# A four-layer transformer kernel: the first attention's norm statistics in parts of four tiles, a quarter of its scores left out, and the first routing spread between shared products

## The edit

- The weights of the first attention are loaded ahead of `x`.
- Statistics (now `bn_stats` and then `bn_aggr`), the addition of epsilon and the power are made for four tiles at a time, the first four ahead of the attention and the other 28 between its first steps. VectorE's part of the attention is written out instead of looped.
- The lower-left quarter of each 256 x 256 score matrix is not computed: it is set once to the masked value, the two halves change places in the buffer, and the mask runs over the other three quarters.
- The second norm's statistics and powers are made in parts of four tiles inside the attention. The normalised rows go straight to their final buffer `xf`, ScalarE copies the transposed tiles out of PSUM to `xfT`, and the router reads those; the GpSimd copy and the VectorE copy are gone.
- The routing is cut into pieces, which VectorE runs after the first eleven shared products; the count on TensorE goes from the second to the sixth product. The ALiBi strips are made after products 16 to 31.

```diff
+        sp.dma_start(wqkv[:], t["L0_attn_W"]).then_inc(w_in, 16)
         for c in range(XC):
             n = NT // XC
             sp.dma_start(x[:, n * c:n * c + n, :], x_dram[:, n * c:n * c + n, :]).then_inc(x_in[c], 16)
...
-        nc.gpsimd.affine_select(out=keep[:], in_=keep[:], compare_op=ALU.is_ge, fill=0.0, base=0,
-                                pattern=[[-P, QT], [1, SEQ]], channel_multiplier=-1).then_inc(const_done, 1)
+        nc.gpsimd.affine_select(out=keep[:], in_=keep[:], compare_op=ALU.is_ge, fill=0.0, base=-P,
+                                pattern=[[P, QT], [1, SEQ]], channel_multiplier=-1).then_inc(const_done, 1)
...
         def rsqrt(n):
 
+            lo = PART_TILES * (n % STATS_PARTS)
+            r4 = rstd[:, lo:lo + PART_TILES]
             pool.wait_ge(var_done, n + 1)
-            nc.gpsimd.tensor_tensor(rstd[:], var[:], minus_half[:], ALU.pow).then_inc(rstd_done, 1)
+            nc.gpsimd.tensor_scalar(r4, mean_var[:, lo:lo + PART_TILES, 1], LN_EPS, None, ALU.add).then_inc(eps_done, 1)
+            pool.wait_ge(eps_done, n + 1)
+            nc.gpsimd.tensor_tensor(r4, r4, minus_half[:, 0:PART_TILES], ALU.pow).then_inc(rstd_done, 1)
 
...
-        def keep_rows(g, p):
-            wait_apart(pool, (h4_done, g + 1))
-            nc.gpsimd.tensor_copy(xf[:, bass.ds(GT * g, GT), :], h4[:, p]).then_inc(xf_done, 1)
-        pipelined(pool, keep_rows, NG, 0)
...
-        dve.wait_ge(rstd_done, 1)
-        dve.wait_ge(const_done, 2)
-        dve.wait_ge(alibi_done, 1)
-        for i in reversed(range(NH)):
-            last = nc.vector.tensor_scalar(alibi[:, i, :], alibi[:, 0, :], SLOPES[i], MAX_BIAS, ALU.mult, ALU.min)
+        def part_stats(k):
+            dve.wait_ge(x_in[k * PART_TILES // (NT // XC)], 16)
+            tiles = range(PART_TILES * k, PART_TILES * k + PART_TILES)
+            for i in tiles:
+                last = nc.vector.bn_stats(stats[:, i, :], x[:, i, :])
+            last.then_inc(parts_read, 1)
+            dve.wait_ge(parts_read, k + 1)
+            for i in tiles:
+                last = nc.vector.bn_aggr(mean_var[:, i, :], stats[:, i, :])
+            last.then_inc(var_done, 1)
+        for q in range(2):
+            nc.vector.memset(scores[:, q, 0, 0:P], -NEG)
 
...
+                if c % 2 == 1:
+                    dve.wait_ge(stats_done, QT * (c + 1))
+                    dve.wait_ge(var_done, STATS_PARTS + c // 2)
+                    for i in range(QT * (c - 1), QT * (c + 1)):
+                        last = nc.vector.bn_aggr(mean_var[:, i, :], stats[:, i, :])
+                    last.then_inc(var_done, 1)
...
-                nc.vector.scalar_tensor_tensor(out=scores[:, q], in0=bank[3 + q][:].rearrange("p (u k) -> p u k", u=QT),
-                                               scalar=float(D) ** -0.5, in1=keep[:], op0=ALU.mult,
+                raw, masked = (v[:].rearrange("p u k -> p (u k)")[:, P:QT * SEQ] for v in (scores[:, q], zeros_masked))
+                nc.vector.scalar_tensor_tensor(out=raw, in0=bank[3 + q][:, P:QT * SEQ], scalar=float(D) ** -0.5,
+                                               in1=keep[:].rearrange("p u k -> p (u k)")[:, P:QT * SEQ], op0=ALU.mult,
                                                op1=ALU.mult).then_inc(s_read, 1)
                 dve.wait_ge(s_read, c + 1)
-                nc.vector.tensor_scalar(zeros_masked[:], scores[:, q], 0.0, NEG, ALU.is_equal,
-                                        ALU.mult).then_inc(mask_a, 1)
+                nc.vector.tensor_scalar(masked, raw, 0.0, NEG, ALU.is_equal, ALU.mult).then_inc(mask_a, 1)
                 wait_apart(dve, (mask_a, c + 1))
                 for u in range(QT):
-                    last = nc.vector.tensor_tensor_reduce(scores[:, q, u, :], scores[:, q, u, :], zeros_masked[:, u, :],
-                                                          -1.0, 3e38, ALU.add, ALU.min, negmax[:, q, u:u + 1])
+                    first = P * u
+                    last = nc.vector.tensor_tensor_reduce(scores[:, q, 1 - u, first:SEQ], scores[:, q, 1 - u, first:SEQ],
+                                                          zeros_masked[:, 1 - u, first:SEQ], -1.0, -NEG if u else 3e38,
+                                                          ALU.add, ALU.min, negmax[:, q, u:u + 1])
...
+        def norm4(g):
+            dve.wait_ge(rstd_done, STATS_PARTS + g + 1)
+            for i in range(GT * g, GT * g + GT):
+                last = nc.vector.tensor_scalar(xf[:, i, :], x[:, i, :], mean_var[:, i, 0:1],
+                                               rstd[:, i:i + 1], ALU.subtract, ALU.mult)
+            last.then_inc(h4_done, 1)
+        part_stats(0)
+        for b in range(BATCH + 3):
+            step(b, b % 2)
+            for k in range(1, STATS_PARTS):
+                if k // 2 == b:
+                    part_stats(k)
+            if b >= BATCH:
+                norm4(b - BATCH)
+        for g in range(3, NG):
+            norm4(g)
+        dve.wait_ge(rstd_done, 2 * STATS_PARTS)
+        link(nc.vector.tensor_tensor(ln_tmp[:], mean_var[:, :, 1], rstd[:], ALU.mult))
+        link(nc.vector.tensor_tensor(ln_tmp[:], ln_tmp[:], rstd[:], ALU.mult))
+        nc.vector.tensor_scalar(r_rms, ln_tmp[:], RMS_EPS, None, ALU.add).then_inc(ms_done, 1)
...
+        def route_logits():
+            dve.wait_ge(router_mm, NG)
+            dve.wait_ge(rms_done, 1)
+            dve.wait_ge(const_done, 3)
+            link(nc.vector.tensor_tensor(logits, bank[6][:, 0:256].rearrange("p (t e) -> p t e", e=E0),
+                                         r_rms.unsqueeze(2).to_broadcast([P, NT, E0]), ALU.mult))
+            highest(logits, rs[1])
...
+        def route_first():
+            first_of(rs[0], oh[:, 0])
+            link(nc.vector.scalar_tensor_tensor(out=rest, in0=oh[:, 0], scalar=-BIG, in1=logits, op0=ALU.mult, op1=ALU.add))
+            dve.wait_ge(gate_mm, 1)
+            nc.vector.tensor_tensor(bo[:], bank[7][:, P:2 * P], bo[:], ALU.add)
+            nc.vector.tensor_copy(w_gate[:], bank[7][:, 0:E1]).then_inc(gate_done, 1)
+        def route_second():
+            first_of(rs[2], oh[:, 1])
+            nc.vector.tensor_tensor(rs[4], rs[3], rs[1], ALU.subtract).then_inc(d12_done, 1)
+            nc.vector.tensor_tensor(picked_b, oh[:, 0], oh[:, 1], ALU.add).then_inc(picked, 1)
+        def route_weights():
+            dve.wait_ge(e2_done, 1)
+            link(nc.vector.tensor_scalar(rs[6], rs[5], 1.0, None, ALU.add))
...
+        def between_products(n):
+            if n == 0:
+                route_logits()
+            if n == 1:
+                route_first()
+            if n == 2:
+                highest(rest, rs[3])
+            if n == 3:
+                route_second()
+            if n == 6:
+                totals_upto(count_mm)
+            if n == 7:
+                ranks(rank)
+                route_rank(0)
+            if n == 8:
+                route_rank(1)
+                route_weights()
+            if n == 9:
+                route_slots()
+            if n == 10:
+                gate_norms()
+                dve.wait_ge(alibi_done, 1)
+            if 16 <= n < 32:
+                h = 31 - n
+                nc.vector.tensor_scalar(alibi[:, h, :], alibi[:, 0, :], SLOPES[h], MAX_BIAS, ALU.mult, ALU.min)
 
 
...
+                    if isinstance(g, int):
+                        between_products(8 * g + c)
...
-            act.wait_ge(xft_done, g + 1)
-            nc.scalar.activation(xfT[:, bass.ds(GT * P * g, GT * P)], xf_tile[:, p], ACT.Copy).then_inc(xfT_done, 1)
+            act.wait_ge(tr4_done, g + 1)
+            nc.scalar.activation(xfT[:, bass.ds(GT * P * g, GT * P)], bank[p][:], ACT.Copy).then_inc(xfT_done, 1)
...
+                if isinstance(g, int) and 8 * g + c == 6:
+                    act.wait_ge(d12_done, 1)
+                    nc.scalar.activation(rs[5], rs[4], ACT.Exp).then_inc(e2_done, 1)
...
-                    last = nc.tensor.matmul(bank[3 + q][:, SEQ * u:SEQ * u + SEQ], qk[:, q, P * u:P * u + P],
-                                            hT[:, q], start=True, stop=True)
+                    last = nc.tensor.matmul(bank[3 + q][:, SEQ * (1 - u) + P * u:SEQ * (2 - u)], qk[:, q, P * u:P * u + P],
+                                            hT[:, q, P * u:SEQ], start=True, stop=True)
...
+        def turn_rows(g):
+            pe.wait_ge(h4_done, g + 1)
+            if g >= 2:
+                pe.wait_ge(xfT_done, g - 1)
+            for j in range(GT):
+                last = nc.tensor.transpose(bank[g % 2][:, P * j:P * j + P], xf[:, GT * g + j, :], ident[:])
+            last.then_inc(tr4_done, 1)
+        def route(g):
+            pe.wait_ge(xfT_done, g + 1)
+            for i in range(GT * g, GT * g + GT):
+                last = nc.tensor.matmul(bank[6][:, E0 * i:E0 * i + E0], xfT[:, P * i:P * i + P], w_router, start=True, stop=True)
+            last.then_inc(router_mm, 1)
+        turn_rows(0)
```

(141 more changed lines are left out.)

## The program it belongs to

```python
# x: [16, 256, 128] float32
x = x + attn0(layernorm(x))      # one head, d=128
#   s = q k^T / sqrt(128); s = triu(s); s[s == 0] = -9e15; softmax(s) v
x = x + ffn0(layernorm(x))       # the routing starts from this second norm
#   xn = xf * rsqrt(mean(xf*xf) + eps); logits = xn @ router_w.T     # 8 experts
#   top 2 of 8, 640 places per expert, earlier tokens first
#   routed = sum over the 2 chosen experts: (silu(xg rg) * (xg ru)) rd
#   shared = (silu(xf sg) * (xf su)) sd                              # 1024 hidden
x = x + attn1(layernorm(x))      # 16 heads, ALiBi
x = x + ffn1(layernorm(x))       # top 1 of 8 experts
```

## The kernel as it stood

| what | before |
|---|---|
| median of 3 runs | 962.93 us (961.61 to 963.31) |
| the profiled execution, time / span | 971.0 us / 969.3 us |
| TensorE matmul busy | 771.3 us, 80% |
| VectorE busy | 524.0 us, 54% |
| ScalarE busy | 409.7 us, 42% |
| GpSimd busy | 440.9 us, 45% |
| sends of token rows (GpSimd, 64) | first 153.3 us, last 253.7 us, 967 ns each |
| last shared down products end, routed experts begin | 325.0 us |

### Profiler output for the unedited kernel

One profiled execution on the slowest core, in us unless ns is written; L12 is line 12 of the kernel. 1 busy time (PEld: TensorE's weight loads), 2 busy tenths in 40 slices (PEclk: granted clock), 3 DMA queues, 4 the chain that ended last, 5 costly groups with the idle time before them and its releaser, 6 DMA issues.

```text
span 969.3 us, 18351 instructions
## 1 busy us (share of the span) xinstructions
PE 771.3 (80%) x5227; PEld 530.3 (55%) x5227; DVE 524.0 (54%) x2112; ACT 409.7 (42%) x1012; POOL 440.9 (45%) x770
## 2 busy tenths in 40 slices
PE   0789397999999999992279999999999981039893
PEld 0577373556555677762234556566665550038883
DVE  4688474222233232333086889899887714027672
ACT  0455121111222222321115777877877760025562
POOL 5000516777730024324425675766764432735452
PEclk9999658999999999996555999999999995569997
DMA  9970000111100032311564454554553033111110
GB/s 247 154 233 0 1 1 27 39 44 44 50 0 0 15 106 74 113 52 58 113 126 81 105 113 94 116 108 100 113 98 69 3 111 99 54 55 54 52 49 12
DMA packets 74921, 72.34 MB, mean 75 GB/s; under 512 B 8061, under 2 KB 65488, under 8 KB 72540
## 3 DMA queue, kind: packets, MB, share of 16 engines
q1 hardware_dynamic: 68428, 59.92, 28.1%
q0 software_dynamic: 5600, 11.12, 3.5%
q10 hardware_dynamic: 816, 0.39, 0.2%
HBM read 43.65 MB, written 27.33 MB: 73 GB/s over the span
## 4 chain that ended last, share of the span: by engine, by line
PE 64%; DVE 10%; issue 9%; DMA 6%; POOL 5%; ACT 2%; DVEq 2%; SPq 2%; POOLq 0%; ACTq 0%
PE bank L1531 10%; PE bank L1532 9%; PE bank L1677 6%; PE bank L1630 6%; PE bank L1554 6%; PE bank L1658 5%; PE bank L1583 4%; POOL sorted_rows L802 3%; DMA arena<-arena 3%; DVE rt L1082 2%; PE bank L1489 2%; PE bank L1661 2%; PE bank L1689 2%; SPq L566 1%; DVEq L1193 1%
## 5 line engine op out<-in xcount | busy, mean ns | idle before, releaser
L1082 DVE CUSTOM_DVE_ANT_0 rt<-bank,alibi 128x256 f32<-128x256 f32 x512 | 193.2, 421 | 48.3 <-PE bank L1630 41.2
L1011 DVE TENSOR_TENSOR arena<-arena,bank 128x512 f32<-128x512 f32 (+1 forms) x128 | 75.0, 587 | 194.2 <-ACT arena L1266 174.6
L1293 ACT ACTIVATE arena<-bank 128x512 f32<-128x512 f32 x256 | 151.8, 596 | 44.9 <-PE bank L1658 19.5
L1266 ACT ACTIVATE arena<-bank 128x512 f32<-128x512 f32 (+1 forms) x128 | 66.0, 517 | 209.6 <-PE bank L1532 188.5
L1531 PE MATMUL bank<-arena 128*128 128x320 f32 (+2 forms) x256 | 117.1, 539 | 10.8 <-DVE arena L1011 9.2
L1630 PE MATMUL bank<-arena 72*128 72x256 bf16 x512 | 107.6, 295 | 17.0 <-DMA arena<-qk_parts 9.6
L1532 PE MATMUL bank<-arena 128*128 128x320 f32 (+2 forms) x256 | 111.9, 519 | 0.0
L1658 PE MATMUL bank<-arena 81*128 81x256 bf16 x512 | 106.3, 281 | 5.9 <-DMA arena<-arena 4.0
L785 POOL TENSOR_TENSOR arena<-arena 128x234 f32<-128x234 f32 (+2 forms) x192 | 84.1, 473 | 28.5 <-ACT arena L1293 28.3
L1677 PE MATMUL bank<-arena 128*32 128x256 f32 x1024 | 82.7, 397 | 0.1
L1630 PEld LDWEIGHTS bank<-arena 72*128 72x128 bf16 x512 | 39.6, 103 | 76.3 <-DVE arena L1082 32.2
(11 more groups left out here) (250 smaller groups left out, 1385.1 us busy)
## 6 DMA issues: line engine op xcount, KB each, us to landing
arena<-qk_parts SPq DMA_DIRECT2D x64, 192.0 KB
qk_parts<-arena SPq DMA_DIRECT2D x16, 384.0 KB, 2.8
back_rows<-empty_row SPq DMA_DIRECT2D x1, 4096.0 KB, 39.6
arena<-back_rows SPq DMA_DIRECT2D x16, 256.0 KB, 2.8
arena<-qk_parts SPq DMA_DIRECT2D x32, 128.0 KB
arena<-in_w SPq DMA_DIRECT2D x2, 2048.0 KB, 11.2
xg_rows<-empty_row SPq DMA_DIRECT2D x1, 2580.0 KB, 38.7
arena<-xg_rows SPq DMA_DIRECT2D x8, 322.5 KB, 3.9
```

The costliest lines, as they stand in the source:

```text
L1011: nc.vector.tensor_tensor(out, sil[:, k, 0:out.shape[1]], bank[4 + k][:, 0:out.shape[1]], ALU.mult).then_inc(hid_done, 1)
L1082: last = nc.vector.tensor_tensor_reduce(biased[n % 2 * QT + u], bank[n % 2][:, SEQ * u:SEQ * u + SEQ], alibi[:, h, P * (1 - u):P * (1 - u) ...
L1266: nc.scalar.activation(sil[:, k, 0:width], bank[2 + k][:, 0:width], ACT.Silu).then_inc(sil_done, 1)
L1293: nc.scalar.activation(prT3[:, n % PR].rearrange("p k t -> p (k t)"), bank[2 + n % 2][:], ACT.Exp).then_inc(exp3_done, 1)
```

## On the chip

Faster: a run takes 4.2% less time than it did.

The kernel takes 921.41 us (920.55 to 924.29, 4 runs) against 962.27 us before (961.16 to 963.31): ratio 0.9581, 95% interval 0.9556 to 0.9606, 40.9 us less. The forecast was 928 us, with a range of 914 to 941 us.

A forecast was written before the change was run, and what follows sets the result against it. TensorE was taken as held up by other engines before and after the attention; 43 us gained up to the shared products, less 4 us for routing and 4 us for half clock, gave 928 us, range 914 to 941 us.

The forecast's parts named there:

- The start: Before and in the first attention: it begins about 17 us earlier, first steps cost 7 us back, it ends 10 us earlier.
- the 12 us of the forecast: First attention steps: VectorE time for the other 28 tiles' statistics, some 12 us, of which 7 us were let count.
- The lower-left quarter of the scores: Attention steps: smaller scores save VectorE about 0.4 us per step, which the aggregation takes again.
- From the attention to the shared products: Between attention and shared products: last tile's statistics, four-column power, remaining norms, transpose and copy take about 11 us.
- the forecast start at 104 us: Shared products start near 104 us instead of 151.00 us, where two worth 3.4 us were already done.
- Routing beside the products: First ten shared products: VectorE's 14 us of routing beside their multiplies exceeds TensorE's 17 us, costing about 4 us.
- The sends: Token sends start about 25 us into the shared products, take 105 us, and fit the shared expert's 173 us.
- the rival that they hold up the routed experts: Routing pieces stall products and late sends hold the routed experts by over 43 us: 975 us; slower given 0.03.
- the 8 us given back in the forecast: Shared products: about 4 us lost to VectorE's routing and 4 us to TensorE's half clock.

## Looking back

### Why the prediction was right, and which of its terms were off

**Main cause.** TensorE sets the end, and the kernel before kept it waiting in three places: for all statistics and then 10.1 us of GpSimd's power and VectorE's ALiBi strips ahead of the first attention, 5.44 us of a second power behind it, and 7.44 us behind the routing. The change takes these waits off one chain. With the second norm's power put back into one instruction the kernel took 938.9 us instead of 923.3 us; with the start in one piece (all statistics, one power, the strips ahead of the attention) 933.7 us; with the routing in one run 933.4 us; with the lower-left quarter of the scores computed again 929.0 us; and with all four undone 957.7 us, where the kernel before took 965.8 us beside it. By the start of the first shared down product the same four cost 10.9, 9.5, 7.5 and 3.8 us alone and 29.1 us together; these are the safer sizes, since behind the shared expert kernels with the same work differed by nearly 5 us in their traces (638.6 to 643.4 us, against 644.2 us before). No gain is shown there: that part only moved.

**The start.** Forecast: the attention begins 17 us earlier, its crowded first steps give 7 us back, it ends 10 us earlier. Undoing the start alone moved the first tile by 17.8 us and the end by 9.5 us, so this term was right in size, although the other 28 tiles' statistics that fall into the first steps take 8.3 us of VectorE (6.6 to 14.9 us where they stand in one piece) and not the 12 us of the forecast. Yet the attention ended 14.4 us earlier in the trace of the change than before it. Besides the 9.5 us, 2.9 us come from what I had put at nothing, or from the spread of single traces: with all four parts undone the last two additions began at 100.1 us instead of 103.0 us. Another 0.8 us is the lower-left quarter's where the start is in one piece, and 1.2 us is spread, since a second run of the change ended its attention that much later.

**The lower-left quarter of the scores.** Forecast: the smaller scores save VectorE 0.4 us per step, which the aggregation takes again. That step failed. The settled steps take 8.5 us per pair with either, since VectorE does not set their pace; but in the first four, where it also makes the statistics, the full scores cost 3.4 us, and TensorE's half clock behind its waits is part of that. A mean over 16 equal steps missed the four that were unlike the others.

**From the attention to the shared products.** Forecast: 11 us, for the last tile's statistics, power, norms, transpose and copy. Measured: 16.1 us, against 33.7 us before. The last tile's own work was not what took longest: VectorE's last norm was done at 96.1 us, while TensorE had no gap from 92 us on and came to the first shared product at 105.3 us. It had six groups' transposes and seven groups' router products still to do at 91 us, which the forecast did not count.

```profile
89.91 6.21 DVE L906 TENSOR_SCALAR arena<-xw,mean_var,rstd 128x128 f32<-128x128 f32 x24
...
99.91 1.09 PE L1543 MATMUL bank<-ident,arena 128*128 128x128 f32 x4
...
100.79 3.42 PE L1549 MATMUL bank<-arena 128*128 128x8 f32 x16
```

That stage ran in part at half clock: from 95.1 to 104.2 us TensorE took 9.1 us for three transposes of a group and four router products of a group, which at the lengths just before (0.49 and 0.79 us) take 4.6 us. I had put the half clock into the shared products instead, at 4 us; only the first of them ran at it here, 3.4 us instead of 1.72 us. Without the 4.5 us the stretch would be some 11.6 us (an estimate from these lengths). So the forecast of 11 us is near that by luck: it followed the wrong engine. Against the forecast start at 104 us the first product came at 105.3 us only because the attention had ended 4 us sooner than forecast.

**Routing beside the products.** Forecast: 4 us lost to VectorE. From the first product to the first down product the kernel took 22.9 us, where ten products need 17.2 us: 5.7 us lost. Of these 1.7 us are the half clock in the first product, and 2.4 us are waits; the rest is small pieces, the two products of the count among them. The longest wait, 1.48 us, is not VectorE's work but ScalarE's two table loads for the Exp between SiLUs, which the forecast did not have. Table loads of 1.28 us are what the Trainium skill gives as well, in "ScalarE: Activation LUTs", under "What ACT_TABLE_LOAD costs" (about 1283 ns). It adds about 1380 ns of drain to each switch; here SiLU's end to the next SiLU's start, with two switches and an Exp of 0.23 us, is 2.85 us, so no such drain shows, and the measurement decides.

**The sends.** Forecast: they start 25 us into the shared products, take 105 us as before and end with some 40 us to spare. They took 101 us before and 102 us after. They began 31 us in and ended at 238 us, 42 us ahead of the end of the shared expert; the rival that they hold up the routed experts falls.

**The sum.** The forecast gain was 35 us, the measured gain 40.9 us, of which the traces show 39.2 us up to the first down product. Three terms make up most of the difference. The first shared product came 1.3 us later than forecast. Behind it 5.7 us were lost instead of the 8 us given back in the forecast, as most of the half clock was already spent in the router stage. And the kernel before itself lost 2.5 us there, which the sum left out: its first eight products behind the routing took 16.3 us from 151.0 to 167.3 us for 13.8 us of work, partly at half clock. Its windows (length, PE, PEld, DVE, ACT, POOL, PEclk, DMA, GB/s):

```profile
152.00:154.00 2.00, 2.00 (x4) 0.96 (x3) 0.00 (x0) 0.00 (x0) 1.00 (x4) 0.50 0.00 0
154.00:156.00 2.00, 2.00 (x4) 0.73 (x4) 0.56 (x1) 0.60 (x1) 1.46 (x2) 0.58 0.10 33
```

The small parts of the change, put at nothing, were not nothing. With the four large parts undone they still made the kernel 8.1 us faster than before (6.2 us by the first down product). In the trace the router stage, from its first transpose on, takes 20.1 us there instead of 23.0 us, and the first transpose follows the last attention step 1.4 us sooner. Which of the small parts does it was not measured.

### What to carry to other kernels

A wait of the bounding engine on a long serial stretch (a power of 32 columns, a chain of dependent small operations) goes away when the stretch is cut along the tiles that the waiting engine takes, or laid between its independent products. It can be worth more than its length: with the second power whole TensorE waited 8.90 us, came back at half clock, and reached the first down product 10.9 us later. Work moved beside other work is priced in the steps where it lands, not by the mean over all steps. Before a ScalarE function is put between others, look at whether it brings two table loads with it.

### What the runs showed of the hardware

- TensorE's granted clock fell to 0.50 (1.2 of 2.4 GHz) in the middle of continuous work: in the trace of the change at about 95 us, after 2.50 of 4 us busy at the end of the attention and 3 us without a gap in the router stage, which is transposes and 8-column products. It then stayed at 0.50 for about 14 us in one run and 20 us in another of the same kernel, though TensorE was busy in 2.00 of every 2 us. In all eight traces the half clock of the router stage ended only after the first shared product had begun, never inside the stage; with the second power whole that was at about 124 us, after 25 us of work without a gap. The Trainium skill, "TensorE: Matmul & The Clock Gate", Part 1, has the throttled state as the default and lets activity release it; that activity releases it agrees with the return to 1.00 near 109 and 114 us, but here full occupation in the profile did not release it soon.
- After an idle stretch of 8.1 us in the kernel with the routing in one run, the clock was at or near 0.50 for some 10 us, partly in the wait itself and partly in the products behind it.
- A power on GpSimd costs by its columns: 5.44 to 5.53 us for 32, 1.64 us for 8 (this one with exponent 1/2), 1.04 us for 4.
